# Experts' attention: two-part f16 stacks of 48 rows, two heads to a stack tile, sixteen blocks in one stretch

**Trace summary.** The page is one execution under the profiler, slowest core; times in us unless marked ns, Lnnn a source line. Parts: engine busy times, 40 slices in busy tenths (PEclk is TensorE's granted clock), DMA queues, the critical chain, the costliest instruction groups (busy, mean ns, idle before and its releaser), DMA issues. The chain is left out here.

```text
span 16421.0 us, 1241111 instructions
## 1 busy us (share of the span) xinstructions
PE 14165.0 (86%) x554512; PEld 10068.1 (61%) x554512; DVE 10809.9 (66%) x44622; ACT 5957.5 (36%) x20124; POOL 987.5 (6%) x4295
## 2 busy tenths in 40 slices
PE   6988688788788788699999999999999999999975
PEld 5656222322322322388888888888888888888842
DVE  4885676676576577466666666666666666666622
ACT  3224365265266166133333333333333333333321
POOL 0000000000000000001010101010101010101000
PEclk8999799899899899899999999999999999999988
DMA  0000000100100100200000000000000000000001
GB/s 5 18 16 1 5 0 19 37 0 9 46 1 2 54 0 0 76 9 10 9 10 9 10 9 10 9 10 9 10 9 10 9 10 9 10 9 10 6 31 35
DMA packets 203567, 227.41 MB, mean 14 GB/s; under 512 B 19280, under 2 KB 185664, under 8 KB 195136
## 3 DMA queue, kind: packets, MB, share of 16 engines
q1 hardware_dynamic: 196640, 206.38, 4.2%
q0 software_dynamic: 6688, 17.84, 0.4%
HBM read 138.14 MB, written 84.97 MB: 14 GB/s over the span
## 5 line engine op out<-in xcount | busy, mean ns | idle before, releaser
L1330 PE MATMUL banks<-l_wh,l_state 128*16 128x128 f16 x524288 | 8047.6, 219 | 812.0 <-DVE l_state L1402 604.5
L1330 PEld LDWEIGHTS banks<-l_wh,l_state 128*16 128x16 f16 x524288 | 7368.8, 90 | 1490.9 <-DVE l_state L1402 746.5
L1038 DVE TENSOR_REDUCE r_best<-banks 128x1 f32<-128x512 f32 x3840 | 2422.6, 685 | 568.1 <-PE banks L1031 552.9
L1351 ACT ACTIVATE l_gates<-l_z 128x24 f32<-128x24 f32 x4096 | 912.1, 223 | 4902.6 <-DVE l_z L1387 4883.6
L1168 ACT ACTIVATE t_probs<-banks 128x1024 f32<-128x1024 f32 x2048 | 2020.2, 1022 | 1057.6 <-PE banks L1134 1052.3
L1385 DVE STREAM_TRANSPOSE l_turned<-banks 128x128 f32<-128x128 f32 x4096 | 1295.3, 316 | 291.5 <-PE banks L1330 170.1
L1390 DVE TENSOR_TENSOR l_kept<-l_gates,l_cell 128x8 f32<-128x8 f32 x4096 | 685.3, 167 | 1197.2 <-ACT l_gates L1351 1197.2
L1134 PE MATMUL banks<-g_qs,g_ks 99*128 (+1 forms) x4096 | 1276.1, 398 | 192.0 <-PEq L66 155.5
L1398 DVE TENSOR_TENSOR l_state<-l_opened,l_squashed 128x8 f16<-128x8 f32 x4096 | 806.8, 197 | 824.6 <-ACT l_squashed L1359 823.7
L1031 PE MATMUL banks<-g_ks,g_qs 96*128 96x512 bf16 x3840 | 1337.3, 393 | 0.1
L1416 POOL COPY l_past<-l_h 128x8 f32 x4096 | 815.5, 199 | 7980.9 <-DVE l_state L1402 7980.5
(11 more groups left out here) (259 smaller groups left out, 9643.4 us busy)
## 6 DMA issues: line engine op xcount, KB each, us to landing
projections<-p_stage SPq DMA_DIRECT2D x128, 512.0 KB, 3.2
l_xin<-projections SPq DMA_DIRECT2D x1024, 64.0 KB
hidden_states<-l_past POOLq DMA_DIRECT2D x128, 128.0 KB, 3.3
b_past<-hidden_states SPq DMA_DIRECT2D x16, 1024.0 KB
m_weights<-in_L_ffn_w SPq DMA_DIRECT2D x192, 64.0 KB, 1.9
f_wi<-in_L_ffn_lstm_wi_f SPq DMA_DIRECT2D x4, 1024.0 KB, 4.8
f_wi<-in_L_ffn_lstm_wi_b SPq DMA_DIRECT2D x4, 1024.0 KB, 6.8
w_raw<-in_L_ffn_lstm_wh_f SPq DMA_DIRECT2D x4, 1024.0 KB
```

The costliest lines, as they stand in the source:

```text
L1038: c.nc.vector.tensor_reduce(self.best[:, m:m + 1], c.psum[:, MAX_BANK + m % MAX_RING, :], AX, ALU.max).then_inc(c.reduced, 1)
L1330: last = nc.tensor.matmul(c.psum[32 * j:32 * j + ROWS * HALVES, d, 0:COLS], state[:, d, at:at + ROWS * HALVES], wh[:, part, d, e, k, first ...
L1351: nc.scalar.activation(gates[:, d, 0:3 * UNITS], z[:, d, 0:3 * UNITS], ACT.Sigmoid, scale=1 / PRODUCT).then_inc(sems["gated"][d], 1)
```

**Starting point.**

- time, median of 3 runs: 16451.08 us
- profiled execution: its own time / its span: 16422.61 us / 16421.0 us
- PE (TensorE matmul) busy: 14165.0 us, 86%
- DVE (VectorE) busy: 10809.9 us, 66%
- ACT (ScalarE) busy: 5957.5 us, 36%
- mean granted TensorE clock: 0.951
- L1038, reductions to maxima, 3840 of them: 2422.6 us busy, mean 685 ns
- L1168, exponentials of 1024 elements, 2048 of them: 2020.2 us busy, mean 1022 ns
- L1134, scores, 4096 matmuls: 1276.1 us busy
- L1031, scores for the maxima, 3840 matmuls: 1337.3 us busy
- L1141, value products, 8192 instructions: 1150.5 us busy

**Computes.**

```python
def _expert(x, p):
    ...
    h = _ln(jax.nn.relu(x @ ew1 + eb1) @ ew2 + eb2, eg, ebeta)
    qkv = h @ aiw + aib
    q, k, v = jnp.split(qkv, 3, axis=-1)
    ...
    q, k, v = (heads(q), heads(k), heads(v))
    attn = jax.nn.softmax(jnp.einsum('bhqd,bhkd->bhqk', q, k) * SCALE, axis=-1)
    o = jnp.einsum('bhqk,bhkd->bhqd', attn, v).transpose(0, 2, 1, 3).reshape(h.shape)
    h = o @ aow + aob
    hf = _lstm_dir(h, wif, whf, bf)
    hb = _lstm_dir(h[:, ::-1], wibk, whbk, bbk)[:, ::-1]
    ...

def _forward(x, router_w, router_b, *p):
    outs = jax.vmap(lambda pe: _expert(x, pe))(tuple(p))
    ...
```

**Modification.** Q and K of all 16 heads are projected with features on the partitions. ScalarE writes the f16 rounding of each, VectorE the f16 remainder. 96 copies by DMA per expert place these parts in stacks of 48 rows (high, high, low against high, low, high), the even head of a pair at rows 0 to 47 and the odd head at rows 64 to 111. `balance_heads` multiplies the Q and K weights by powers of two that are each other's inverse, to keep both in f16's range. The maxima of the first block are formed among the V projections. `full_attention` is one block of instructions for all 16 blocks of the attention: VectorE reduces two score tiles (1024 columns) with one instruction, the maxima become one f16 row per head, divided by 2^15 against a row of 2^15 in the key stack, turned by VectorE and placed by 16 small DMAs per block. Exponentials are taken from single banks (512 elements) in a ring of three, and the output is copied by ScalarE.

```diff
-PARTS = 6
-STACK = PARTS * HD
+STACK = 3 * HD
+EXPERT_HEADS = W // HD
+BLOCKS = GROUPS * BLKS
+PAIR_JOBS = 2 * 4 * BLKS
+ROW_SCALE = 2.0 ** 15
+PROB_SLOTS = 12
...
-            qkv = c.sb(m1, "f_qkv", [P, TILES, 3 * W])
+            qs, ks = c.sb(m1, "g_qs", [P, HEAD_PAIRS, T], F16), c.sb(m1, "g_ks", [P, HEAD_PAIRS, T], F16)
+            v4 = c.sb(m1, "g_v4", [P, TILES, EXPERT_HEADS, 32])
+            best = c.sb(m1, "r_best", [P, 2, 2 * PAIR_JOBS])
+            neg = c.sb(m1, "r_neg", [P, 2, GH * 4])
+            rows16 = c.sb(m1, "r_rows", [P, 2, 32], F16)
+            turned = c.sb(m1, "r_turned", [P, 2, 32], F16)
+            highest = Highest(c, qs, ks, best, neg, rows16, turned)
             with ExitStack() as m2:
+                halves = v4[:, :, :, :].rearrange("p i h d -> p (i h d)").rearrange("p (x i n) -> p x i n", x=2, i=TILES)
+                h, squares = halves[:, 0, :, :], halves[:, 1, :, :]
...
-                hid, h = c.sb(m2, "f_hid", [P, KT, T]), c.sb(m2, "f_h", [P, TILES, W])
+                hid = c.sb(m2, "f_hid", [P, KT, T])
                 win, bin_ = c.sb(m2, "f_in_w", [P, KT, 3 * W]), c.sb(m2, "f_in_b", [P, 3 * W])
+                bqk, norm = c.sb(m2, "f_qk_b", [P, 2 * KT]), c.sb(m2, "f_norm", [P, 2, KT])
...
+                balance_heads(c, win, bin_, bqk, norm)
+                project_heads(c, hid, win, bin_, bqk, oT, qs, ks, v4, highest)
+            full_attention(c, qs, ks, v4, oT, highest)
...
+def balance_heads(c, win, bin_, bqk, norm):
+    nc = c.nc
+    QK = 2 * W
...
+            @block.tensor
+            def _(pe):
+                pe.wait_ge(c.vectored, 1)
+                for k in range(KT):
+                    nc.tensor.matmul(c.psum[:, 0, :], gain[:, k, :], square[:, k, :], start=(k == 0), stop=(k == KT - 1))
+                for k in range(KT):
+                    last = nc.tensor.matmul(c.psum[:, 1, :], shift[:, k, :], win[:, k, 0:QK], start=(k == 0), stop=(k == KT - 1))
+                last.then_inc(c.multiplied, 1)
+            @block.vector
+            def _(dve):
+                step = Chain(dve, c.stepped)
+                step(nc.vector.tensor_copy(gain[:, :, :], norm[:, 0, :].unsqueeze(2).to_broadcast([P, KT, P])))
+                step(nc.vector.tensor_tensor(gain[:, :, :], gain[:, :, :], gain[:, :, :], ALU.mult))
+                step(nc.vector.tensor_copy(shift[:, :, :], norm[:, 1, :].unsqueeze(2).to_broadcast([P, KT, P])))
+                nc.vector.tensor_tensor(square[:, :, :], win[:, :, 0:QK], win[:, :, 0:QK], ALU.mult).then_inc(c.vectored, 1)
+                dve.wait_ge(c.multiplied, 1)
+                step(nc.vector.tensor_tensor(size[:, :], c.psum[:, 1, :], bin_[:, 0:QK], ALU.add))
+                step(nc.vector.tensor_tensor(size[:, :], size[:, :], size[:, :], ALU.mult))
+                step(nc.vector.scalar_tensor_tensor(out=size[:, :], in0=c.psum[:, 0, :], scalar=float(W), in1=size[:, :],
+                                                    op0=ALU.mult, op1=ALU.add))
+                step(nc.vector.tensor_reduce(most[:, :], size[:, :].rearrange("p (s n) -> p s n", s=2), AX, ALU.max))
+                step(nc.vector.tensor_scalar(most[:, :], most[:, :], 1e-30, None, ALU.max))
...
+                for s in range(2):
+                    step(nc.vector.tensor_scalar(win[:, :, s * W:(s + 1) * W], win[:, :, s * W:(s + 1) * W], factor[:, s:s + 1], None,
+                                                 ALU.mult))
+                    step(nc.vector.tensor_scalar(bqk[:, s * KT:(s + 1) * KT], bqk[:, s * KT:(s + 1) * KT], factor[:, s:s + 1], None,
+                                                 ALU.mult))
+        c.clear()
+class Highest:
...
+    def multiply(self, unit, m):
+        c, (g, b) = self.c, divmod(unit, BLKS)
+        p, i, kb = 2 * g + m // 16, m // 4 % 4, m % 4
+        for hh in range(2):
+            at = 64 * hh
+            last = c.nc.tensor.matmul(c.psum[:, 4 + 2 * (m % 2) + hh, :], self.qs[at:at + STACK, p, b * BLK + i * P:b * BLK + (i + 1) * P],
+                                      self.ks[at:at + STACK, p, kb * BLK:(kb + 1) * BLK], start=True, stop=True)
+        return last
+    def reduce(self, unit, m):
+        c = self.c
+        return c.nc.vector.tensor_reduce(self.best[:, unit % 2, 2 * m:2 * m + 2], c.psum[:, 4 + 2 * (m % 2):6 + 2 * (m % 2), :], AX, ALU.max)
+    def negate(self, step, unit):
+        nc, at = self.c.nc, unit % 2
+        step(nc.vector.tensor_reduce(self.neg[:, at, :].rearrange("q (h x) -> q h x", h=2),
+                                     self.best[:, at, :].rearrange("q (x k h) -> q h x k", k=BLKS, h=2), AX, ALU.max))
+        step(nc.vector.tensor_scalar(self.rows16[:, at, 0:GH * 4], self.neg[:, at, :], -1 / ROW_SCALE, None, ALU.mult))
+        return nc.vector.transpose(self.turned[:, at, :], self.rows16[:, at, :])
+    PLACES = 16
+    def place(self, sp, unit):
+        c, at, (g, b) = self.c, unit % 2, divmod(unit, BLKS)
+        for hh in range(2):
+            row = 64 * hh + STACK
+            for p in range(2):
+                to = self.qs[row:row + 1, 2 * g + p, b * BLK:(b + 1) * BLK].rearrange("o (i a r) -> o i a r", i=4, a=4)
+                for a in range(4):
+                    first = 32 * a + 8 * hh + 4 * p
+                    sp.dma_start(to[:, :, a, :], self.turned[first:first + 4, at, :]).then_inc(c.placed[at], 16)
+def project_heads(c, hT, win, bin_, bqk, oT, qs, ks, v4, highest):
+    nc = c.nc
+    sides = [(s, m) for m in range(KT) for s in range(2)]
+    heads_per = P // HD
+    split = oT[:, :, :].bitcast(F16).rearrange("p g (x t) -> p (g x) t", t=T)
+    with ExitStack() as mem:
...
+        def stack_part(stack, h, n):
+            at = 64 * (h % 2) + HD * n
+            return stack[at:at + HD, h // 2, :]
+        with nc.Block() as block:
+            @block.sync
+            def _(sp):
+                sp.wait_ge(c.vectored, 1)
+                for row in (STACK, 64 + STACK):
+                    sp.dma_start(ks[row:row + 1, :, :].rearrange("o p (x n) -> o (p x) n", n=P), scale[:, :]).then_inc(c.loaded, 16)
+                for m in range(KT):
+                    sp.wait_ge(c.evacuated, 8 * (m + 1))
+                    for h in range(m * heads_per, (m + 1) * heads_per):
+                        for n, part in enumerate((high, high, low)):
+                            sp.dma_start(stack_part(qs, h, n), part(0, m)[strip(h), :]).then_inc(c.stacked[h // 2], 16)
+                        for n, part in enumerate((high, low, high)):
+                            sp.dma_start(stack_part(ks, h, n), part(1, m)[strip(h), :]).then_inc(c.stacked[h // 2], 16)
+                sp.wait_ge(c.turned, 1)
+                highest.place(sp, 0)
+                sp.wait_ge(c.placed[0], 16 * highest.PLACES)
...
+            @block.tensor
+            def _(pe):
+                for j in range(4 * len(sides)):
+                    (s, m), b = sides[j // 4], j % 4
+                    if j >= 4:
+                        pe.wait_ge(c.evacuated, j - 3)
+                    for k in range(KT):
+                        last = nc.tensor.matmul(c.psum[:, j % 4, :], win[:, k, s * W + m * P:s * W + (m + 1) * P],
+                                                hT[:, k, b * BLK:(b + 1) * BLK], start=(k == 0), stop=(k == KT - 1))
+                    last.then_inc(c.multiplied, 1)
+                for i in range(TILES):
+                    j = 4 * len(sides) + i
+                    pe.wait_ge(c.evacuated, j - 3)
+                    for k in range(KT):
+                        last = nc.tensor.matmul(c.psum[:, j % 4, 0:W], hT[:, k, i * P:(i + 1) * P], win[:, k, 2 * W:3 * W],
+                                                start=(k == 0), stop=(k == KT - 1))
+                    last.then_inc(c.multiplied, 1)
+                    for n in (2 * i, 2 * i + 1):
+                        if n % 16 == 0:
+                            pe.wait_ge(c.stacked[n // 16], 16 * 12)
+                        if n >= 2:
+                            pe.wait_ge(c.reduced, n - 1)
+                        highest.multiply(0, n).then_inc(c.scored, 1)
             @block.scalar
             def _(act):
...
+                for j in range(4 * len(sides)):
+                    (s, m), b = sides[j // 4], j % 4
+                    act.wait_ge(c.multiplied, j + 1)
+                    nc.scalar.activation(high(s, m)[:, b * BLK:(b + 1) * BLK], c.psum[:, j % 4, :], ACT.Identity,
+                                         bias=bqk[:, s * KT + m:s * KT + m + 1]).then_inc(c.activated, 1)
+            @block.vector
+            def _(dve):
...
+                for j in range(4 * len(sides)):
+                    (s, m), b = sides[j // 4], j % 4
+                    dve.wait_ge(c.activated, j + 1)
+                    nc.vector.scalar_tensor_tensor(out=low(s, m)[:, b * BLK:(b + 1) * BLK], in0=c.psum[:, j % 4, :],
+                                                   scalar=bqk[:, s * KT + m:s * KT + m + 1],
```

(241 more changed lines are left out.)

74 lines of the change are left out of this document (6 added, 68 removed).

**Estimate beforehand.** VectorE's 32 wide reductions were to bound a block at 38 us (40.5 with waits), TensorE about 34. Per expert 933 us became about 680, some 255 less, 1,020 over four, plus a little from the clock: 15,400 us, range 15,180 to 15,780.

**Effect.** Run time went down by 3.2%.

| | before | after |
|---|---|---|
| time, median | 16451.82 us (16443.56 to 16460.04, 4 runs) | 15934.56 us (15922.54 to 15937.35, 4 runs) |
| ratio after / before | | 0.9684, 95% interval 0.9673 to 0.9696 |
| profiled execution: own time / span | 16422.61 / 16421.0 us | 15934.39 / 15932.8 us |
| mean granted TensorE clock | 0.951 | 0.939 |

The kernel is 517 us faster, about half of the 1,051 us that were forecast, and the time lies above the range.

A forecast was written before the change was run, and what follows sets the result against it.

The forecast's parts named there:

- waits for the row copies and the ring of banks together: Each attention block: waits for row copies and the shallow ring of banks add some 2 us.
- 40.5 us a block for all sixteen: Attention of each expert: a block falls from 53.4 to 40.5 us, 648 us for sixteen.
- the case in which every block takes over 60 us: Attention blocks: sixteen small copies arrive so late that the kernel takes some 16,600 us; chance of slower 0.04.
- a clock that stays up: TensorE's clock: being continuous, it gives a little more beyond the 1,020 us saved; not sized separately.
- 38 us a block: Attention block without waits: 32 reductions of 1024 elements at about 1.16 us, with the short chain behind them.
- 3.2 us a block: VectorE's maxima in a block: reductions of 1024 elements at about 1.16 us replace those of 512 at 0.63.
- The strongest rival: Attention's TensorE products: row pairs run one after the other, a block takes 46 us, near 15,750 us; no separate chance.
- first maxima 37, balancing and the last row copy 18: Ahead of each expert's attention, after the change: first maxima need 37 us, balancing and last row copy about 18.
- 35 and 25: Ahead of each expert's attention, before the change: first maxima 35 us, first head split some 25 us.

**Why the direction was right and the size wrong.**

**The main cause of the missing half.** The forecast was 15,400 us, in a range of 15,180 to 15,780; measured were 15,935. Each block's 16 small copies of row maxima (0.2 KB each) are issued one after another by SyncE, 9.8 us in all, while the next block's scores could start some 4.4 us after the maxima are ready. TensorE waits 6.5 us at each of 60 block borders, 393 us in total, and runs at the half clock behind each wait and through each expert's whole last block. Issuing the products for the maxima four key tiles earlier, with every copy kept, gave 15,377 us instead of 15,935; cutting the copies to four per block gave 15,295 us. So 558 to 640 us hung on this one order of work: the 393 us of waiting and, for the rest, above all the work done at the lower clock, 21 us in each expert's last block alone. 535 us were missing from the forecast.

**The step that failed.** The forecast gave 2 us a block to waits for the row copies and the ring of banks together, 40.5 us a block for all sixteen. Measured were 47.6 us for the first fifteen blocks and 59 us for the last. Over four experts that is 426 and 74 us more, 500 of the 535. (38 us without the waits and 2 for them make 40; the 40.5 has half a microsecond more without a source.) The number of copies was in the diff and their time was not priced: a bound on issuing 16 DMAs in a row was needed and set against the 4 us that a lead of four pair jobs (the products for the next maxima, issued ahead) leaves between the finished maxima and the next scores. The forecast did name copies that arrive late, but only as the case in which every block takes over 60 us. The Trainium skill, page "DMA: Bandwidth & Descriptors", section "Issuing engines are not separate DMA queues", says that the sequencer time to initiate a DMA "is usually small relative to the DMA itself". For these copies the trace shows otherwise: an issue every 0.61 us, and TensorE free to start 1.1 us after the last issue had ended; with four copies instead of sixteen no wait was left.

**What the clock adds.** The forecast expected a little back from a clock that stays up. It went the other way: the mean granted clock fell from 0.951 to 0.939. At a border in the third expert it is 0.50 for the first 3 us after the wait, 0.64 from 3 to 8 us and 1.00 from there; after the last border it stays 0.50 for 59 us while TensorE is busy for 54.9 of them. With the maxima four tiles earlier the same work without a standstill ahead of it ran at 1.00 in about 38 us, some 21 us less per expert.

**The rate of the steady part came out right, in part by luck.** 38 us a block were forecast without the waits, and 2.39 us a key tile were measured, 38.2 a block: VectorE's 32 wide reductions at 1.19 us. That VectorE would set this pace was right. But the forecast credited the wide reduction with 3.2 us a block (64 times 0.63 against 32 times 1.16), and it is worth next to nothing: with twelve pair jobs ahead instead of four the kernel took 15,377 us with wide and 15,388 us with narrow reductions. Narrow ones took 0.60 us each in the new code, not 0.63. What made the tile shorter is that four score tiles instead of four to five are reduced in it, that the reductions follow each other without idle time, and that the matmuls leave room for it. These are read from the traces and were not tried apart.

**The strongest rival was not what happened, and was priced too low.** It held that the two row groups might run one after the other, at 15,750 us. In the traces pairs of matmuls from different row groups start together. The kernel with both heads in the same rows, and twelve pair jobs ahead, took 18,246 us against 15,377 for the same lead with two row groups, because its products no longer overlapped and, above all, its granted clock stayed at 0.50 through the attention. At that same clock a key tile took 5.39 us there and 3.73 us with two row groups. The Trainium skill, page "TensorE: Matmul & The Clock Gate", section "The mechanism", says that tiles of the array in different row groups overlap. The traces agree: a key tile takes 2.39 us where eight products 0.215 us apart and the 1.0 us of the values would need 2.7. What was forecast for the rival left out the clock.

**The stage ahead of the attention.** From the last copy of the turned input (it ends at 5572.8 us before, 4046.3 us after) to the first scores it took 115 us before and takes 112 us now. The forecast put 55 us (first maxima 37, balancing and the last row copy 18) in the place of 60 (35 and 25), 5 us less; so in sum it misses by only 2 us per expert, which is luck. Behind the projections it was 73 us before, not 60 (5615.2 to 5688.1 us). Now balancing takes 15 us (4047.2 to 4062.1 us), the Q and K projections 31 (42 for all three before), the V projection with the first maxima 44, and from the turned maxima to the first scores it is 22 us (4136.7 to 4158.2 us): balancing and the end together are 37 us where 18 were forecast. SyncE was still issuing the 96 copies into the stacks when the first maxima were ready, so their 16 row copies started 5 us late:

```profile
4136.48 0.21 DVE L992 STREAM_TRANSPOSE r_turned<-r_rows 128x32 f16<-128x32 f16 x1
...
4141.98 9.93 SPq L1005 DMA_DIRECT2D g_qs<-r_turned  x16
4153.92 1.28 ACT L1188 ACT_TABLE_LOAD   x1 [60.90 <-PEq L71]
4153.92 0.16 PEld L977 LDWEIGHTS banks<-g_ks,g_qs 48*128 48x128 f16 x4 [20.39 <-issue]
4153.95 1.04 PE L977 MATMUL banks<-g_ks,g_qs 48*128 48x512 f16 x4 [20.12 <-PEq L71]
```

TensorE is idle for 20 us around them.

**What to carry to other kernels.**

When a compute step that hands over data is replaced by many small DMAs, count the issues: so many times 0.6 us on one queue must fit between the moment the data is ready and its first reader, and what is still being issued on that queue counts too. If it doesn't fit, raise the lead or cut the number before anything else. A wait of TensorE can cost more than its length, since the work after it starts at the lower clock: here 393 us of waits were worth 558 to 640 us. Price the stretch behind each wait from rows at that clock. And do not take the price of an instruction over from code with other waits around it: the 0.63 us read in the kernel before became 0.60 in the new one, and with that most of the gain credited to the wider form was gone.

**What the runs showed of the hardware that was not expected.**

- Copies of 0.2 KB from SBUF to SBUF are issued every 0.61 us on SyncE's queue, where each occupies 0.57 us (median); sixteen take 9.8 us.
- A granted clock of 0.50 can outlast busy work: 58.9 us with TensorE busy for 54.9 (score products of 49 rows, no maxima), and in the kernel with all score and maximum products in the same rows 1,350 us with TensorE busy for 1,348. Which property of the work brings the full clock back was not separated.
- A maximum over 1024 elements from PSUM takes 1.17 us and two over 512 take 1.20 us when they follow each other; in the kernel before, with a wait instruction ahead of each, two over 512 took 1.26.
